# Attention scores in another order and pairing, projections ahead of them, and early weights loaded in halves

## The edit

The scores of the first batch go in the order 1, 3, 0, 2, each beside two maxima of the second batch (8, 9, then 12, 13, then 10, 11, then 14, 15), and the scores of groups 4 and 5 are done together, as those of 6 and 7 were. Maxima 4 to 7 are done as one block of four. All projections of keys, queries and values, of both batches, stand ahead of the first scores. The first batch's normalised rows are written, transposed and copied in two halves of the columns; the key and query weights are loaded as two halves each (first halves in `kin_sb` and `wq0_sb`, second halves together in `w1_sb`), and the second batch's rows are loaded before the query weights. The second batch's gates and ups follow one another, `gate_up(2, 0)`, `(3, 0)`, `(2, 1)`, `(3, 1)`. `transpose_u(1)` goes ahead of `gate_up(0, 0)`. The gates' tanh (`grow_gates`, `invert_gates`) moves to the head of ScalarE's and VectorE's lists. Copies move between ScalarE and VectorE: shifts 1 and 2, the first `copy_u`, the first keys and the last `hidT` go to VectorE, one of the queries, the first `x2T` goes to ScalarE. PSUM banks are assigned anew by a list of tenants, `probs`, `shift` and `sigm` get a buffer for each use, and semaphores are one for each event; waits come from the list of tenants.

```diff
+        TENANTS = [
+            [("k", 0, 0), ("k", 0, 1), ("k", 1, 1), ("xT", 1), ("q", 1, 0), ("sT", 3), ("sT", 2), ("sT", 4),
+             ("sT", 6), ("gate", 1), ("up", 2), ("hT", 2)],
+            [("xT_half", 0), ("q", 0, 0), ("q", 0, 1), ("max", 6), ("q", 1, 1), ("sT", 3), ("sT", 2), ("sT", 4),
+             ("sT", 6)],
+            [("xT_half", 1), ("max", 5), ("sT", 1), ("sT", 0), ("sT", 5), ("sT", 7)],
+            [("v", 0), ("k", 1, 0), ("sT", 1), ("sT", 0), ("sT", 5), ("sT", 7)],
+            [("max", 0), ("shift", 0), ("shift", 1), ("max", 12), ("max", 14), ("shift", 3), ("uT", 0), ("aT", 0),
+             ("wo", 0), ("x2T", 0), ("gate", 0), ("hT", 0), ("x2T", 1), ("gate", 2), ("up", 3), ("hT", 3)],
+            [("max", 1), ("max", 4), ("max", 8), ("max", 11), ("shift", 2), ("uT", 1), ("up", 0), ("up", 1),
+             ("hT", 1), ("gate", 3), ("down", 1)],
+            [("max", 2), ("max", 7), ("v", 1), ("max", 13), ("max", 15), ("aT", 1), ("wo", 1), ("down", 0)],
+            [("max", 3), ("max", 9), ("max", 10), ("u", 0), ("u", 1)],
+        ]
+
+
+        SCORED = [0, 1, 2, 3, 4, 5, 6, 7, 8, 9, 12, 13, 10, 11, 14, 15]
+        REDUCED = [1, 2, 3, 0, 7, 6, 5, 4, 9, 8, 12, 13, 10, 11, 15, 14]
...
@@ -186,8 +210,9 @@
 
             sp.dma_start(x0_sb[:], x_in[0]).then_inc(x_loaded[0], 16)
             sp.dma_start(kin_sb[:], kin).then_inc(kin_loaded, 16)
-            sp.dma_start(wq[:].rearrange("p k g n -> p (k g n)"), wq_in).then_inc(wq_loaded, 16)
             sp.dma_start(x1_sb[:], x_in[1]).then_inc(x_loaded[1], 16)
+            sp.dma_start(wq0_sb[:].rearrange("p k n -> p (k n)"), wq_in).then_inc(wq_loaded, 16)
+            sp.dma_start(w1_sb[:], w1_in).then_inc(w1_loaded, 16)
             sp.dma_start(ctx1_sb[:], ctx_in).then_inc(ctx_loaded, 16)
             sp.dma_start(wv[:], wv_in).then_inc(wv_loaded, 16)
             for k in range(DT):
...
@@ -215,6 +240,11 @@
             pool.tensor_copy(identb[:], ident[:]).then_inc(identb_ready, 1)
             pool.memset(negmax[:].rearrange("p n r i c -> p (n r i c)").bitcast(F32), 0.0).then_inc(negmax_zero, 1)
 
+            pool.wait_ge(mask_ready, 1)
+            pool.wait_ge(x_loaded[0], 16)
+            pool.tensor_tensor(bqm[:], bq.unsqueeze(2).to_broadcast([P, DT, PAR]),
+                               mask[:].unsqueeze(1).to_broadcast([P, DT, PAR]), ALU.mult).then_inc(bqm_ready, 1)
+
 
             pool.wait_ge(g_grown, 1)
             pool.tensor_scalar(grown_g[:], grown_g[:], 1.0, 0.0, ALU.add, ALU.add).then_inc(g_plus, 1)
...
+            grow_gates()
+            log1(0)
             inv_std1(0)
-            copy_xT(0)
-            keys(0, 0)
+            copy_xT_half(0)
+            copy_xT_half(1)
+            log1(1)
             keys(0, 1)
             inv_std1(1)
-            grow_gates()
-            copy_xT(1)
             values(0)
+            keys(1, 1)
+            copy_second_xT()
+            keys(1, 0)
+            queries(1, 0)
             copy_shift(0)
-            keys(1, 0)
-            keys(1, 1)
-            for n in range(N):
-                if n % 2 and n < NG:
-                    copy_shift((n + 1) // 2)
-                exp(n)
-                if n == NG - 1:
-                    values(1)
-                    copy_u(0)
-                if n == NG + 1:
-                    copy_shift(3)
-                if n == NG + 2:
-                    inv_std2(0)
+            values(1)
+            exp(1)
+            exp(3)
+            exp(0)
+            exp(2)
+            copy_shift(3)
+            exp(4)
+            exp(5)
+            exp(7)
+            exp(6)
+            log2(0)
+            inv_std2(0)
             copy_u(1)
-            sigmoid(0)
-            copy_aT(1)
-            sigmoid(1)
+            copy_x2T(0)
...
+            def norm_half(k):
+
+                dve.wait_ge(rstd1_done, 1)
+                dve.tensor_scalar(xn[:, 0, k * P:(k + 1) * P], x_sb[0][:, k * P:(k + 1) * P], mv1[:, 0, 0:1],
+                                  rstd1[:, 0:1], ALU.subtract, ALU.mult).then_inc(xn_ready[k], 1)
...
+            def first_queries(r):
+
+                dve.wait_ge(q_done[0][0], 1)
+                dve.scalar_tensor_tensor(out=qm[:, 0, r, :], in0=q_ps[0][0], scalar=bq[:, 0:1],
+                                         in1=mask[:, r:r + 1].to_broadcast([P, P]), op0=ALU.add, op1=ALU.mult)\
+                    .then_inc(qm_ready[0][0], 1)
...
+            invert_gates()
             stats1(0)
-            norm1(0)
-            queries(0, 0)
+            join1(0)
+            norm_half(0)
+            norm_half(1)
             stats1(1)
+            keys(0, 0)
+            first_queries(0)
+            first_queries(1)
+            join1(1)
             queries(0, 1)
+            norm_second()
             dve.wait_ge(negmax_zero, 1)
-            norm1(1)
-            two_max(0)
             two_max(1)
             two_max(2)
-            for u in range(3, 6):
-                two_max(u)
-            queries(1, 0)
+            two_max(3)
+            two_max(0)
+            two_max(7)
+            two_max(6)
+            two_max(5)
+            two_max(4)
             queries(1, 1)
-            for u in range(6, 10):
-                two_max(u)
-            invert_gates()
-            for u in range(10, 15):
-                two_max(u)
+            copy_shift(1)
+            two_max(9)
+            two_max(8)
+            two_max(12)
+            two_max(13)
+            two_max(10)
+            two_max(11)
+            two_max(15)
+            two_max(14)
+            copy_shift(2)
+            copy_u(0)
+            invert(0)
             divide(0)
-            two_max(15)
             copy_aT(0)
             residual(0)
             stats2(0)
+            join2(0)
             norm2(0)
-            copy_x2T(0)
+            invert(1)
             divide(1)
+            copy_aT(1)
             gate(0)
...
+            def need(signal, value=1):
+
+                if awaited.get(signal.name, 0) < value:
+                    awaited[signal.name] = value
+                    pe.wait_ge(signal, value)
...
+            def score(n, *ahead):
+
                 add_shift(n)
                 for t in range(KT):
                     for u in ahead:
                         score_max(u, t)
                     add_scores(n, t)
 
-            def score_two(n):
-                await_score(n)
-                await_score(n + 1)
+            def score_two(n, m):
                 add_shift(n)
-                add_shift(n + 1)
+                add_shift(m)
...
+            def transpose_x_half(k):
+                need(ident_ready)
+                need(xn_ready[k])
+                after_tenant("xT_half", k)
+                pe.transpose(xTh_ps[k], xn[:, 0, k * P:(k + 1) * P], ident[:]).then_inc(xT_done[k], 1)
...
+            need(ones_ready)
             warm(WARM)
             project_k(0, 0)
-            transpose_x(0)
+            transpose_x_half(0)
+            transpose_x_half(1)
+            project_q(0, 0)
             project_k(0, 1)
-            project_q(0, 0)
             project_q(0, 1)
             score_maxima(0, 1, 2, 3)
             project_v(0)
-            transpose_x(1)
+            project_k(1, 1)
+            score_maxima(4, 5, 6, 7)
+            transpose_second_x()
+            project_k(1, 0)
+            turn_shift(0)
             project_q(1, 0)
+            project_v(1)
             project_q(1, 1)
-            score_maxima(4, 5)
-            turn_shift(0)
-            project_k(1, 0)
-            project_k(1, 1)
-            score(0, (6, 7))
-            score(1, (8, 9))
             turn_shift(1)
+            score(1, 8, 9)
+            score(3, 12, 13)
+            score(0, 10, 11)
+            score(2, 14, 15)
             weigh_values(0)
-            score(2, (10, 11))
             weigh_values(1)
-            score(3, (12, 13))
             turn_shift(2)
             weigh_values(2)
-            project_v(1)
             weigh_values(3)
-            score(4, (14, 15))
+            turn_shift(3)
+            score_two(4, 5)
             transpose_u(0)
-            score(5)
+            weigh_values(4)
             transpose_attn(0)
-            weigh_values(4)
-            turn_shift(3)
+            score_two(6, 7)
             project_out(0)
-            score_two(6)
             weigh_values(5)
             weigh_values(6)
+            weigh_values(7)
             transpose_x2(0)
-            weigh_values(N - 1)
+            transpose_u(1)
             gate_up(0, 0)
-            transpose_u(1)
             gate_up(0, 1)
             transpose_attn(1)
             gate_up(1, 0)
             project_out(1)
             transpose_hidden(0)
             gate_up(1, 1)
-            down(0, range(0, FT - 1))
+            down(0)
             transpose_x2(1)
-            down(0, range(FT - 1, FT))
             transpose_hidden(1)
             gate_up(2, 0)
             gate_up(3, 0)
```

(68 more changed lines are left out.)

464 lines of the change are left out of this document (220 added, 244 removed).

## The computation

```python
# x (8, 256, 256), ctx_512 (8, 256, 128), 16 heads of 16, 8 experts, F = 704, all float32
def xattn(q, k, v, Wq, bq, Wk, bk, Wv, bv, Wo, bo):
    qh = (q @ Wq + bq).reshape(B, LQ, 16, 16).transpose(0, 2, 1, 3)
    kh = (k @ Wk + bk).reshape(B, LKV, 16, 16).transpose(0, 2, 1, 3)
    vh = (v @ Wv + bv).reshape(B, LKV, 16, 16).transpose(0, 2, 1, 3)
    attn = softmax(einsum('bhqd,bhkd->bhqk', qh, kh) / 4)
    return einsum('bhqk,bhkd->bhqd', attn, vh).transpose(0, 2, 1, 3).reshape(B, LQ, 256) @ Wo + bo

def ffn(inputs, w1, w3, w2):          # expert e owns 32 of the 256 rows
    x = inputs.reshape(B, 8, 32, 256)
    h = silu(einsum('becd,edf->becf', x, w1)) * einsum('becd,edf->becf', x, w3)
    return einsum('becf,efd->becd', h, w2).reshape(B, 256, 256)

x = x + tanh(g_xattn) * xattn(layernorm(x), ctx_512, ctx_512, ...)
x = x + tanh(g_ffn) * ffn(layernorm(x), w1, w3, w2)
```

## The kernel as it stood

| what | value |
|---|---|
| time, median of 3 runs | 58.57 us (58.44 to 59.74) |
| time of the profiled execution | 58.38 us |
| its span, slowest core | 56.4 us (cores 55.7 to 56.4) |
| TensorE matmuls busy | 50.3 us, 89% |
| TensorE weight loads busy | 28.5 us, 50% |
| VectorE busy | 26.0 us, 46% |
| ScalarE busy | 25.8 us, 46% |
| GpSimd busy | 4.0 us, 7% |
| granted TensorE clock | 1.00 on all cores |
| share of the chain that ended last | TensorE 78%, DMA 7%, ScalarE 4%, VectorE 4% |

### One profiled run, no edit

How to read it: one execution, slowest core, us unless ns; L and a number is a source line. 1 busy time by engine, 2 the same in 40 slices (tenths; PEclk the granted TensorE clock), 3 DMA queues, 4 the chain that set the end, 5 groups by cost and what they waited for, 6 DMA issues and landing times.

```text
span 56.4 us, 1410 instructions; the slowest of 8 cores (55.7 to 56.4 us)
## 1 busy us (share of the span) xinstructions
PE 50.3 (89%) x584; PEld 28.5 (50%) x584; DVE 26.0 (46%) x56; ACT 25.8 (46%) x54; POOL 4.0 (7%) x14
## 2 busy tenths in 40 slices
PE   0999999789889999999999589999999999999910
PEld 0333766487556765768566254345544445443500
DVE  3742037982968586309816230560883004821030
ACT  4412164141742973767632945845730499213000
POOL 4600000200000157000000000000000000000000
PEclk9999999999999999999999999999999999999999
DMA  0592999999999999999999999963000000020002
GB/s 0 122 224 80 278 213 267 337 297 301 324 266 311 370 315 311 355 287 355 326 295 267 258 238 282 224 154 116 17 0 0 12 0 6 6 93 0 0 0 93
DMA packets 4118, 10.44 MB, mean 185 GB/s; under 512 B 464, under 2 KB 1232, under 8 KB 3856
## 3 DMA queue, kind: packets, MB, share of 16 engines
q1 hardware_dynamic: 4112, 10.36, 65.7%
HBM read 10.10 MB, written 0.26 MB: 184 GB/s over the span
## 4 chain that ended last, share of the span: by engine, by line
PE 78%; DMA 7%; ACT 4%; DVE 4%; issue 1%; SPq 1%
PE psum L695 18%; PE psum L727 10%; PE psum L547 10%; DMA kin_sb<-in_early 7%; PE psum L635 6%; PE psum L600 6%; PE psum L501 4%; PE psum L534 4%; PE psum L665 4%; PE psum L591 4%; PE psum L710 3%; PE psum L522 3%; PE psum L646 2%; ACT probs L272 2%; PE psum L567 2%; PE psum L673 1%
## 5 line engine op out<-in xcount | busy, mean ns | idle before, releaser
L374 DVE TENSOR_REDUCE negmax<-psum 128x2 bf16<-128x512 f32 x16 | 10.3, 692 | 5.5 <-PE psum L547 5.5
L695 PE MATMUL psum<-w,x2T 128*32 128x352 f32 x128 | 10.7, 464 | 0.0
L272 ACT ACTIVATE probs<-psum 128x1024 f32<-128x1024 f32 x8 | 8.2, 1020 | 4.6 <-PE psum L600 4.6
L547 PE MATMUL psum<-ks,qm 32*128 32x256 f32 x64 | 8.6, 400 | 0.4 <-DVE negmax L374 0.3
L600 PE MATMUL psum<-qm,ks 32*128 32x256 f32 x64 | 7.4, 379 | 0.0
L547 PEld LDWEIGHTS psum<-ks,qm 32*128 32x128 f32 x64 | 5.4, 184 | 1.2 <-DVE negmax L374 0.7
L695 PEld LDWEIGHTS psum<-w,x2T 128*32 128x32 f32 x128 | 3.5, 109 | 4.3 <-issue 4.2
L635 PE MATMUL psum<-probs,v_sb 128*32 128x128 f32 x128 | 5.2, 279 | 0.6 <-ACT probs L272 0.5
L600 PEld LDWEIGHTS psum<-qm,ks 32*128 32x128 f32 x64 | 5.2, 184 | 0.1
L484 PE MATMUL psum<-ones 128*128 128x512 bf16 x8 | 3.6, 631 | 1.5 <-DVE ones L345 1.5
L635 PEld LDWEIGHTS psum<-probs,v_sb 128*32 128x32 f32 x128 | 3.0, 109 | 2.5 <-ACT probs L272 1.7
(11 more groups left out here) (67 smaller groups left out, 58.5 us busy)
## 6 DMA issues: line engine op xcount, KB each, us to landing
w<-in_w SPq DMA_DIRECT2D x16, 352.0 KB, 10.9
w2a<-in_w2a SPq DMA_DIRECT2D x2, 1024.0 KB, 19.3
w2b<-in_w2b SPq DMA_DIRECT2D x2, 384.0 KB, 20.8
wo_sb<-in_wo SPq DMA_DIRECT2D x1, 384.0 KB, 11.2
kin_sb<-in_early SPq DMA_DIRECT2D x1, 256.0 KB, 3.9
wq<-in_early SPq DMA_DIRECT2D x1, 256.0 KB, 4.8
out<-fin SPq DMA_DIRECT2D x2, 128.0 KB, 1.7
x_sb<-in_early SPq DMA_DIRECT2D x1, 132.0 KB, 2.6
```

Source lines behind the costliest of these rows:

```text
L272: act.activation(probs[:, n % NG].rearrange("p i t r q -> p (i t r q)"), sT_ps[n % 2].rearrange("p i c -> p (i c)"), ACT.Exp, scale=SCALE) ...
L374: dve.tensor_reduce(both, max_ps(u), AX_X, ALU.max, negate=True)\
L547: last = pe.matmul(max_ps(u)[:, r, :], qm[tile_rows(i), half, r, :], ks[tile_rows(i), b, g, :], start=True, stop=True)
L695: last = pe.matmul((gate_ps, up_ps)[t][n][rows, :], x2T[:, b, k, rows], w13[:, c, k, e, t, :], start=(k == 0), stop=(k == DT - 1))
```

## Forecast, written ahead of the run

TensorE was taken to set the time from 5.1 to 53.8 us. Sum: 58.57 - 1.1 (block) - 0.2 (front) - 1.0 (waits) = 56.3, plus 0.2 for new waits: 56.5 us, range 55.6 to 57.6.

## Timing with the edit

New time over old: 0.9653, so faster.

The changed kernel took 56.53 us (median of 4 runs, 56.40 to 57.35), the kernel before 59.03 us (median of 4, 58.44 to 59.74). The ratio is 0.9653, 95% interval 0.9618 to 0.9687: faster by 3.5%. The medians take in every run; the ratio leaves out runs in which a few cores were slower by some per cent, as happens now and then with any kernel on eight cores, and so it is not the quotient of the medians. The profiled execution took 56.48 us (before 58.38), its span is 54.5 us (before 56.4), and its slowest core is core 0.

A forecast was written before the change was run, and what follows sets the result against it.

The forecast's parts named there:

- A block less, 1.1 us: Score blocks: units 4 to 7 and groups 4 and 5 are paired, nine blocks become eight, 1.1 us less.
- 16 instructions take as long as 8: Score products use 32 of 128 rows each; four row groups run side by side, so 16 instructions take as long as 8.
- Projections fill waits, 1.0 us: Projections before the scores and the last three weighings behind the output projection fill TensorE's waits; 1.0 us counted.
- four waits: TensorE waits at 11.0, 14.4, 16.2 and 30.7, some 3 us in all, of which 1.0 us was counted as gain.
- New waits, 0.2 us on VectorE: VectorE gets two shift copies; 0.2 us allowed for new waits there, raising 56.3 to 56.5.
- Everything later keeps its work of about 20 us: After the filled waits, everything later was to keep its work of about 20 us.
- The front gets 0.2 us earlier: Start of the kernel: first maxima expected some 0.2 us earlier than 8.55.
- the maxima free of the queries' copy: Front: the maxima no longer stand behind the 0.50 us query eviction, one reason for the 0.2 us earlier start.
- the smaller first load: Front: the keys' load is smaller, one reason for first maxima some 0.2 us earlier.
- The tanh ahead of the statistics costs 0.8 us: Start: the tanh chain on ScalarE, GpSimd and VectorE stands ahead of the first statistics and costs about 0.8 us there.

## Looking back

### Why the forecast time was right, and where its reasons were not

The forecast was 56.5 us, the measured time 56.53. The sum was 1.1 us for a score block less, 1.0 us for waits filled by projections, 0.2 us for an earlier front, and 0.2 us back for new waits, with everything later unchanged. The block holds. The front had the wrong sign, the new waits were larger and on another engine, and TensorE's busy time fell by more than the sum had. That the errors cancelled is luck.

The main cause: TensorE needs 2.8 us less from the first score product to its last product (45.20 us before, 42.41 after, on the least disturbed core). It is busy 43.45 us of this before and 40.90 after, and idle 1.75 and 1.51. Two parts are shown by experiment. A half-filled score block less between full-array products is worth 0.8 to 1.1 us: with such a block put back among the maxima the stretch took 43.53 us, with one put back among the scores 43.19. The second batch's value projection, which now runs where TensorE would stand waiting for VectorE and ScalarE, is worth 1.2 us: with it put back behind the third weighing the stretch took 43.61. With all three put back it took 45.50 us, the sum of the three, and the kernel 1.0189 times the time before (1.0133 to 1.0244). That kernel has two half blocks more than the changed one and so one block more than the kernel before; that it is slower than the kernel before does not show that the two parts are the whole gain. The other 0.5 to 0.8 us were not isolated.

- "A block less, 1.1 us": right in size. With maxima 4 to 7 in two halves held apart by transposes, TensorE took 1.1 us more; with the scores of groups 4 and 5 held apart, 0.8 us more, since the exponential of group 4 then comes in time. Either run has the nine blocks of the kernel before.
- "16 instructions take as long as 8": right, but not because of the block structure in the program. Split into two halves that follow each other directly, the 16 instructions of maxima 4 to 7 still took 1.19 us. Those of the scores of groups 4 and 5, with their shift products, took 1.42 in place of 1.19, which a shorter wait behind them hid. What costs is the full-array product next to a half-filled block, not the split.
- "Projections fill waits, 1.0 us": near in size, wrong in detail. The forecast took four waits for some 3 us; they are the copies, the reduction and the exponential in the chain, 2.58 us long, and TensorE stood idle for 1.50 us of them (0.47, 0.22, 0.26 and 0.55). The first three are gone, 0.95 us. Putting back the values alone cost 1.2 us: TensorE then stood 0.66 us, until VectorE's reductions of maxima 4 to 7 and ScalarE's copy of the first shift had ended, 0.08 us apart. The fourth, on an exponential ahead of a weighing, was not filled.
- "New waits, 0.2 us on VectorE": too small, and the engine was another. TensorE now waits for exponentials twice, 0.53 us at 25.3 and 0.46 us at 29.7, 0.99 us where it was 0.55 before. Taken with the three waits that are gone, idle time in the stretch fell by 0.24 us, where the forecast had 0.8.
- "Everything later keeps its work of about 20 us": 0.3 us too much. From the first gates to the end it took 20.17 us with the transposes of u (0.6 us) inside before, and 19.26 us without them after; 20.17 - 0.6 - 19.26 = 0.3. The busy time of the gate and up products fell from 10.7 to 10.3 us with no change in one instruction's length. The weighings, ahead of that stage, show another such saving: 16 products standing alone hold TensorE for 0.57 us until its next row starts (18.24 to 18.81 before), 32 in a row for 1.01 (20.63 to 21.64 after), so two side by side save 0.13 us. There are three such pairs now, one of which the late values undo. The gates and the weighings together would make up most of the rest of the 2.8 us. It is read from the rows, and no run put it back alone.
- "The front gets 0.2 us earlier": this step failed, in sign. The first maxima began 0.45 us later on the slowest core (9.00 against 8.55) and 0.2 us later in the median (8.46 against 8.25), though the first query product began 0.5 us earlier (6.41 against 6.96, medians of eight cores). Seven further kernels with the same front had medians of 8.68 to 8.97 and, once, 9.11. What came between on the slowest core is in its rows: a wait of 0.24 us for the first query weights, and 0.27 us in which the second query product waits until the first has been copied out of the bank they share. The forecast had the maxima free of the queries' copy; 0.62 us of it stands in the chain at 7.69. On three of the eight cores TensorE also waited 0.2 to 0.3 us for the second halves of the key and query weights, which come fifth in the queue; before, the second key product had its weights from the first load and ran at 6.58 without a wait. The forecast looked at the smaller first load alone. With the query weights loaded ahead of the second batch's rows and a bank of its own for the second query product, the first maxima came no earlier (8.22 to 8.91 us on seven cores, 10.15 on one), since on four cores VectorE then held back the first keys' copy, on the worst by standing 1.76 us on the second batch's rows. How much each of the waits costs stays open.
- "The tanh ahead of the statistics costs 0.8 us": near for the statistics, which began 0.64 us after the first rows had landed (3.62 against 2.98), but not for the front. With the tanh moved back the first maxima were no earlier and the ratio was the same, 0.9659. With the query weights loaded first all cores waited on the rows that come out of these statistics; the tanh moved back together with that was not tried.

On the slowest cores the account is: front +0.45, first maxima to last product -2.80, a pause of core 0 told below +0.39, together -1.96; the end of TensorE's work went from 53.76 to 51.80. Beside the forecast the front missed by 0.65 us, idle time in the stretch fell by 0.24 us in place of 0.8, and busy time by 2.55 us (2.16 on core 0, with its pause) in place of 1.1.

### What to carry to other kernels

Products on a quarter of the rows should be filled up to four row groups, or at least stand next to other such products: two half-filled blocks of maxima back to back overlap by themselves (1.19 us), while the same two with a full-array product between them cost 1.1 us more. Put independent full-array work where TensorE will come to wait for another engine, and judge the place by when everything the next product needs ends: the data, and the copy that frees its PSUM bank. When early loads are cut or reordered, go through every engine's list for who stands on which load: an engine that waits in order for a late one also holds up the copies behind it.

### What the runs showed of the hardware that was not expected

**A wait for a load can cost more than its length.** In the kernel with the query weights first, on the core whose TensorE waited 1.39 us in the front, in the end for a load, the granted clock fell afterwards. The windows of that core (length, busy time of each engine, granted clock, DMA):

```profile
6.00:8.00 2.00, 0.68 (x4) 0.52 (x4) 0.78 (x3) 0.15 (x1) 0.00 (x0) 0.99 1.03 257
8.00:10.00 2.00, 1.82 (x6) 1.60 (x6) 0.63 (x4) 0.86 (x3) 0.00 (x0) 0.50 0.98 289
10.00:12.00 2.00, 2.00 (x19) 1.37 (x18) 0.80 (x2) 0.00 (x0) 0.00 (x0) 0.66 0.97 292
12.00:14.00 2.00, 2.00 (x18) 1.56 (x21) 1.99 (x4) 0.96 (x2) 0.00 (x0) 1.00 1.00 307
```

0.50 is the lower of the two levels, 1.2 GHz; it stands behind the wait. The same key product took 1.19 us there and 0.60 us on another core. This core ended at 53.35 us where the other seven ended at 50.77 to 52.05, and the slowest core is the time of the kernel. The Trainium skill, TensorE: Matmul & The Clock Gate, Part 1, says that the gate gives half the clock to an engine that has been idle and the full one to a busy engine; these rows agree. In other runs late cores showed the same lengths (1.22 and 1.06 us) while their granted clock read 1.00, so the lengths of the rows are the surer sign. Core 1 of the kernel with the tanh late is one: it waited 0.47 and 0.24 us in the front, its products then took these lengths, and from the first query product to the first maxima it needed 3.04 us where core 2 needed 2.06.

**TensorE pauses with nothing to wait for.** In the middle of a run of 32 weighing products, which take 1.08 us on core 1 of the changed kernel, core 0 needed 1.47 us. It was longest in the kernel with maxima 6, 7 and 4, 5 held apart (core 7):

```profile
22.61 1.07 PE L747 MATMUL psum<-probs,v_sb 128*32 128x128 f32 x30
25.40 0.41 PE L747 MATMUL psum<-probs,v_sb 128*32 128x128 f32 x2 [1.71 <-issue]
```

It stands between two of these products, with no wait in the program there. It always stands in the same place, the weighings of groups 2 and 3: five cores of the changed kernel show it, with 0.15 to 0.47 us, and each of the six other kernels that keep these two side by side shows it on two to five cores. The four kernels in which the value projection stands between the two, the kernel before and the three with the values late, show it on none of their 32 cores. The run of 32 products at 20.63 never shows it. So it goes with this order, and its cause stays open.
